# A graph network on eight cores: four row slots while loading, 33 steps of further tiles in the lent bank, a warm-up in three parts, a later copy of r

## The chip, the cores and the metric

The kernel runs on all eight cores of one Trainium2 chip as one launch. The time is the device time in microseconds of the slowest core; it is given as the median of several runs. Each core computes 256 of the 2048 output rows, but repeats the first two propagations for all rows, so the cores don't talk to each other.

## The reference

Four layers follow each other on x (2048 x 512) with the same matrix adj (2048 x 2048), each added to its input and normalised. Cut to what matters:

```python
x = _layernorm(x + _L0_gnn_ref(x, adj, adj), axis=-1)      # Coefficient2 @ adjacent_mat(adj) @ x
x = _layernorm(x + _L1_gnn_ref(x, adj, ...), axis=-1)      # attention over relation pairs
x = _layernorm(x + _L2_gnn_ref(x, adj, ...), axis=-1)      # quantised: adj @ quant(relu(quant(x) @ w))
x = _layernorm(x + _L3_gnn_ref(x, adj, ...), axis=-1)      # softmax over q k' at the entries of adj, then relu
```

adj is the sparse symmetric adjacency matrix with ones on its diagonal, scaled as D^-1/2 A D^-1/2. The kernel rebuilds the 0/1 pattern B of adj and works with B and row scales; alongside it checks that adj has the form that permits this (symmetric, of rank-one scale), and would branch to a general version otherwise.

## The kernel before

**Tiling.** P is 128, T is 16 row tiles, D is 512. All of B is kept in SBUF as fp16; a value matrix is kept as a pair of fp16 halves (high and low), so a product B x v takes two 512-column matmuls for each of the 16 x 16 pairs of tiles, 512 for one pass. Three passes follow: the first (v1, from x), the second (v2, from the first's result), the third (v3, after the quantised support) for the rows that the core needs.

**Loading, the row loop.** SyncE (SP) issues for each row tile k the 1 MB of adj (L402) and the 256 KB of x (L403), 1.31 MB together. adj rows go through three slots `stage[k % SLOTS]` of the arena; before row n is issued, SP waits until row n-3 is used (L394, `slot_free`: ScalarE's sum and VectorE's mask). Row 0 comes in two halves with semaphores of their own. For each row ScalarE sums it (`summed`, L557 for row 0, L563; the copy that this writes goes to `unread[k % 2]` and is not read), GpSimd makes the scale dz of three small instructions (L480 to L482), ScalarE writes the high half of v1 (`v1_high`, L569); VectorE makes the mask (`b_rows`, L777 for row 0, L768, L769) and, after the high half, the low one (`v1_low`, L790). These stand in each engine's program order row by row, so ScalarE's sum of row k+1 stands behind the high half of row k.

**TensorE (PE) in the row loop.** After 40 warm-up matmuls of 256 columns (L1384) comes row 0 (`first_block`, L1405, 14 matmuls, first all high and then all low halves), and the turn of r by two small matmuls (L1408). Then, for each row k, it waits for the low half `v1_low` and adds row k to the seven output tiles whose PSUM banks are resident (L1416, 14 matmuls). The eighth bank (RESIDENT, 7) is lent in turn to tiles 7, 8, 9 and 10: FILLERS lists (tile, first k, end k, row step after which it runs), 28 steps of two matmuls (L1393). When a tile's part is done, VectorE copies the bank to `part_sum` (`part_out`, L796), and PE's next tile in this bank waits for that copy. The first filler also waits for the copy of the turned r (L888), because r was turned into the same bank. VectorE makes that copy in row 1's turn, between the mask and the low half; SP waits for it after it has issued row 5 (L414), and stores r to DRAM, from where it is later broadcast to all partitions (`r_row`).

**After the row loop.** PE finishes tiles 7 to 15 (`product`, L1435), those of the lent bank from where their fillers ended. VectorE and ScalarE turn each finished tile into v2 (`first_out` L808, L810, `v2_high` L575, `v2_low` L815). After tile 7 VectorE takes statistics of the layer's weights (`weight_mean`, L823, L825); PE has a small matmul for their mean behind tile 10 (L1448), which waits for these, and one for the variance behind tile 11 (L1452). In between run the checks of adj (`symmetric`, `scaled`, `squared`), for which SP loads adj and its transpose through the slots of the row loop and a spare slot.

**Third pass.** PE transposes gathered rows (`turn_b`, L1552), ScalarE copies the halves of such a transpose to SBUF (`turned`, L663), and PE multiplies with them (L1535). VectorE normalises a finished tile (L1106, L1123), ScalarE writes its high half (`x3_high`, L667), VectorE its low one (`x3_low`, L1127), and PE transposes that pair (`turn_x`, L1573).

## Time and profile before

| | us |
|---|---|
| median of 3 runs | 378.58 (378.37 to 379.09) |
| the profiled execution's own time | 379.31 |
| its span on the slowest core, first to last instruction | 376.2 |
| spans of the eight cores | 373.9 to 376.2 |
| PE busy with matmuls | 360.1 (96% of the span) |
| VectorE, ScalarE, GpSimd busy | 274.2, 169.5, 75.3 |

The profile is that of core 7, the slowest, if nothing else is said. PE is TensorE's matmuls, PEld its weight loads, DVE VectorE, ACT ScalarE, POOL GpSimd, SP SyncE; L12 is line 12 of the kernel. The profiled execution took 3.1 us more than its span, and 0.73 more than the median. Matmuls overlap, so the ends of a run of them are modelled; their starts are compared.

### The profile page before, as it was taken

To read this page: it belongs to the slowest core of one execution; us is meant where nothing else is said; L and a number is where in the kernel's file an instruction comes from. 1 tells how busy PE (TensorE), PEld (TensorE's weight loads), DVE (VectorE), ACT (ScalarE), POOL (GpSimd) and SP (SyncE) were. 2 spreads that over 40 slices of the span, in tenths; PEclk is the share of its full clock that TensorE was granted. 3 is DMA by queue.
4 is the path that set the end of the run, shared out by engine and by line. 5 is a ranking of instruction groups with operands and counts; after the bars stand their busy time and mean duration, and the time that the engine had idled before them with its cause. 6 is when DMAs were issued, how large, how long until landed. Compare 5 with 4: busy or idle time off the path is not lost.

```text
span 376.2 us, 5494 instructions; the slowest of 8 cores (373.9 to 376.2 us)
## 1 busy us (share of the span) xinstructions
PE 360.1 (96%) x2059; PEld 178.4 (47%) x2059; DVE 274.2 (73%) x556; ACT 169.5 (45%) x228; POOL 75.3 (20%) x139
## 2 busy tenths in 40 slices
PE   6698999999999999999999999999998999999994
PEld 4233444344444444444444445554455757555542
DVE  1476766569988648899988767896568867497684
ACT  3565567533252613565654344423435354342440
POOL 6222322320000004022321121101247323101001
PEclk9699999999999999999999999999999999999998
DMA  6999999990035553667544304014546940000001
GB/s 156 331 297 309 331 321 338 331 338 38 0 106 195 182 169 105 177 173 231 153 106 139 122 28 140 29 36 134 189 148 223 306 144 28 3 0 2 0 3 57
DMA packets 16349, 57.54 MB, mean 153 GB/s; under 512 B 2217, under 2 KB 3009, under 8 KB 13250
## 3 DMA queue, kind: packets, MB, share of 16 engines
q1 hardware_dynamic: 12530, 45.12, 39.0%
q0 software_dynamic: 1344, 7.87, 6.1%
q10 hardware_dynamic: 2448, 4.20, 2.9%
q8 instruction: 16, 0.26, 0.3%
q14 instruction: 11, 0.09, 0.1%
HBM read 52.45 MB, written 4.73 MB: 152 GB/s over the span
## 4 chain that ended last, share of the span: by engine, by line
PE 72%; ACT 8%; DMA 6%; DVE 5%; POOL 5%; issue 3%; SPq 0%; ACTq 0%; POOLq 0%; DVEq 0%
PE psum L1435 37%; PE psum L1535 13%; DMA arena<-in_adj 6%; ACT big L563 5%; PE psum L1468 3%; PE psum L1622 3%; POOL small L481 2%; PE psum L1416 2%; PE psum L1405 2%; PE psum L1660 1%; PE psum L1596 1%; PE psum L1585 1%; PE psum L1674 1%; PE psum L1552 1%; POOL small L480 1%
## 5 line engine op out<-in xcount | busy, mean ns | idle before, releaser
L1435 PE MATMUL psum<-big 128*128 128x512 f16 x744 | 165.4, 379 | 0.0
L1435 PEld LDWEIGHTS psum<-big 128*128 128x128 f16 x744 | 71.9, 98 | 83.1
L1535 PE MATMUL psum<-big 128*128 128x512 f16 x256 | 58.7, 379 | 0.8 <-ACT big L663 0.8
L1416 PE MATMUL psum<-big 128*128 128x512 f16 x210 | 47.9, 380 | 2.1 <-DVE big L790 1.8
L1535 PEld LDWEIGHTS psum<-big 128*128 128x128 f16 x256 | 24.2, 98 | 26.8 <-issue 1.0
L494 POOL TENSOR_SCALAR small<-small 128x1 f32<-128x1 f32 x16 | 11.2, 697 | 118.7 <-DVE small L924 118.7
L1416 PEld LDWEIGHTS psum<-big 128*128 128x128 f16 x210 | 19.5, 98 | 29.7 <-DVE big L790 8.0
L611 ACT ACTIVATE arena<-psum,small 128x512 f32<-128x512 f32 x16 | 11.0, 689 | 47.0 <-PE psum L1468 47.0
L563 ACT ACTIVATE big<-arena 128x2048 f32<-128x2048 f32 x15 | 28.5, 1897 | 2.2 <-DMA arena<-in_adj 2.2
L790 DVE SCALAR_TENSOR_TENSOR big<-arena,small,big 128x512 f16<-128x512 f32 x16 | 12.0, 750 | 20.5 <-ACT big L569 20.5
L575 ACT ACTIVATE big<-arena,small 128x512 f16<-128x512 f32 x16 | 11.5, 722 | 34.0 <-DVE arena L810 26.3
L582 ACT ACTIVATE arena<-arena,small 128x2048 f32<-128x2048 f32 (+15 forms) x16 | 19.1, 1194 | 13.5 <-DVE arena L877 13.5
L931 DVE SCALAR_TENSOR_TENSOR arena<-psum,small,arena 128x512 f32<-128x512 f32 x16 | 12.0, 749 | 15.9 <-PE psum L1435 15.9
L569 ACT ACTIVATE big<-arena,small 128x512 f16<-128x512 f32 x16 | 11.6, 724 | 23.6 <-POOL small L482 23.6
L877 DVE SCALAR_TENSOR_TENSOR arena<-arena,small 128x2048 f32<-128x2048 f32 (+15 forms) x16 | 21.4, 1345 | 0.0
L541 POOL TENSOR_SCALAR small<-small 128x1 f32<-128x1 f32 x10 | 5.9, 587 | 72.2 <-DVE small L924 49.1
L584 ACT ACTIVATE arena<-arena,small 128x2048 f32<-128x2048 f32 (+15 forms) x16 | 19.3, 1205 | 0.5
L769 DVE TENSOR_SCALAR_CACHE_REDUCE big<-arena 128x1920 f16<-128x1920 f32 (+14 forms) x15 | 18.2, 1211 | 0.0
L923 DVE BATCH_NORM_STATS2 small<-arena 128x6 f32<-128x512 f32 x24 | 16.7, 694 | 0.8
L615 ACT ACTIVATE big<-arena,small 128x512 f16<-128x512 f32 x16 | 11.5, 719 | 11.2 <-DVE arena L950 11.2
L1468 PE MATMUL psum<-arena,big 128*128 128x512 f16 x64 | 16.4, 379 | 0.1
L870 DVE SCALAR_TENSOR_TENSOR arena<-arena 128x2048 f32<-128x2048 f32 (+9 forms) x10 | 13.8, 1392 | 3.3 <-DMA arena<-in_adj 3.3
(258 smaller groups left out, 483.5 us busy)
## 6 DMA issues: line engine op xcount, KB each, us to landing
arena<-in_adj SPq DMA_DIRECT2D x16, 1024.0 KB, 8.8
arena<-in_x SPq DMA_DIRECT2D x16, 256.0 KB, 9.2
x_scratch<-arena ACTq DMA_DIRECT2D x16, 256.0 KB, 4.2
arena<-in_adj SPq DMA_DIRECT2D x3, 512.0 KB, 6.8
arena<-row_scratch SPq DMA_DIRECT2D x1, 1024.0 KB, 11.7
arena<-in_adjT SPq DMA_DIRECT2D x1, 1024.0 KB, 11.9
big<-in_L_w SPq DMA_DIRECT2D x1, 1024.0 KB, 13.6
arena<-in_W_k SPq DMA_DIRECT2D x1, 1024.0 KB, 7.3
```

Of the source, the lines that this page charges most:

```text
L563: act.activation(unread[k % 2], stage[k % SLOTS], ACT.Copy, accum_out=row_sum[:, k:k + 1])\
L582: act.activation(part, part, ACT.Square, bias=mem.minus_half).then_inc(S("squared"), 1)
L584: act.activation(part, part, ACT.Square, bias=minus_quarter, accum_out=miss[:, i:i + 1])\
L769: dve.tensor_scalar(B[:, k, k * P:N], stage[k % SLOTS][:, k * P:N], 0.0, 0.0, ALU.not_equal, ALU.add, accum_out=count[:, k:k + 1]).then_in ...
L790: dve.scalar_tensor_tensor(v1[:, k, 1, :], x[:, k, :], dz[:, k:k + 1], v1[:, k, 0, :], ALU.mult, ALU.subtract).then_inc(S("v1_low"), 1)
L870: dve.scalar_tensor_tensor(turned_slot(i), turned_slot(i), 1.0, plain_slot(i), ALU.mult, ALU.not_equal, accum_out=asym[:, i:i + 1]).then_i ...
L877: dve.scalar_tensor_tensor(plain_slot(i), plain_slot(i), r[:, i:i + 1], r_row[:, i * P:N], ALU.mult, ALU.mult, accum_out=rho_sum[:, i:i + ...
L923: chained(dve.bn_stats(stats, buf))
L1416: last = pe.matmul(psum[:, j, :], B[:, k, j * P:(j + 1) * P], v1[:, k, h, :], start=(k == 0 and h == 0), stop=(k == T - 1 and h == 1), ski ...
L1435: last = pe.matmul(psum[:, bank(s), :], B[:, k, i * P:(i + 1) * P], v[:, k, h, :], start=(k == first and h == 0), stop=(k == T - 1 and h = ...
L1468: last = pe.matmul(psum[:, 6 + m % 2, :], qT[m % 2][:, k, :], wq8[:, k, :], start=(k == 0), stop=(k == K4 - 1))
L1535: last = pe.matmul(psum[:, bank(THIRD + t), :], b_turned(t, k), v3[:, k, h, :], start=(k == 0 and h == 0), stop=(k == T - 1 and h == 1), s ...
```

## The change

The row loop gets slots of its own number: rows 0 to 15 go through four, the fourth in SBUF space that was the second `unread` buffer; all sums now write to one `unread` buffer. Loads after the rows use three slots again, counted from their own beginning, and the spare one as before. SP's wait for the copied r stands behind the issue of row 6 instead of 5, and VectorE makes this copy in row 2's turn instead of row 1's. FILLERS holds 33 steps: 5, 8, 10 and 10 for tiles 7 to 10, where it held 4, 8, 10 and 6, and the first starts after row 1 instead of row 0. The warm-up has three parts: 40 matmuls as before, 14 when the first half of row 0 has landed, 17 when its mask is made. In the third pass, at m == OWN, two lines of ScalarE's order are exchanged: the copy of the next transpose's first half comes before the high half of tile 1.

```diff
-SLOTS = 3
+SLOTS, ROW_SLOTS = 3, 4
-WARM_UP = 40
+WARM_UP = (40, 14, 17)
-FILLERS = (((7, 0, 1, 0), (7, 1, 2, 1), (7, 2, 3, 2), (7, 3, 4, 3)),
-           ((8, 0, 2, 4), (8, 2, 4, 5), (8, 4, 6, 6), (8, 6, 8, 7)),
-           ((9, 0, 2, 8), (9, 2, 4, 9), (9, 4, 6, 10), (9, 6, 8, 11), (9, 8, 10, 12)),
-           ((10, 0, 2, 13), (10, 2, 6, 14)))
+FILLERS = (((7, 0, 2, 1), (7, 2, 3, 2), (7, 3, 4, 3), (7, 4, 5, 4)),
+           ((8, 0, 3, 5), (8, 3, 6, 6), (8, 6, 8, 7)),
+           ((9, 0, 2, 8), (9, 2, 5, 9), (9, 5, 7, 10), (9, 7, 10, 11)),
+           ((10, 0, 2, 12), (10, 2, 5, 13), (10, 5, 10, 14)))
-    unread = [pair_b[:, 4 * b:4 * b + 4].rearrange("p k h d -> p (k h d)").bitcast(FP32) for b in range(2)]
+    unread, fourth = (pair_b[:, 4 * b:4 * b + 4].rearrange("p k h d -> p (k h d)").bitcast(FP32) for b in range(2))
-    stage = [carve(32768 + 8192 * s, [N], FP32) for s in range(SLOTS)]
+    stage = [carve(32768 + 8192 * s, [N], FP32) for s in range(SLOTS)] + [fourth]
     def slot(n):
 
+        if n < CHECK:
+            return n % ROW_SLOTS
         if n < SPARE:
-            return n % SLOTS
-        if n == SPARE:
-            return SLOTS
-        return slot(n - SLOTS - 1)
+            return (n - CHECK) % SLOTS
+        return ROW_SLOTS if n == SPARE else slot(n - SLOTS - 1)
 
     def slot_before(n):
 
-        return n - SLOTS if n < SPARE else n - SLOTS - 1
+        return max((i for i in range(n) if slot(i) == slot(n)), default=-1)
...
-                elif n >= SLOTS:
+                elif slot_before(n) >= 0:
                     for name, value in slot_free(slot_before(n)):
                         sp.wait_ge(S(name), value)
...
-                if n == SLOTS + 2:
+                if n == SLOTS + 3:
 
                     sp.wait_ge(S("r_turned"), 1)
...
                 if m == OWN:
                     xT_out(0)
+                    turned(m + 1, 0)
                     x3_high(1)
-                    turned(m + 1, 0)
                     turned(m + 1, 1)
                     xT_out(m - 1)
...
                 b_rows(k)
-                if k == 1:
+                if k == 2:
                     dve.wait_ge(S("r_psum"), 1)
                     dve.tensor_copy(r_turned, psum[0:T, HT - 1, 0:P]).then_inc(S("r_turned"), 1)
                 v1_low(k)
...
             pe.wait_ge(S("ident_f"), 1)
-            for n in range(WARM_UP):
-                pe.matmul(psum[:, 0, 0:2 * P], ident[:], mem.mean_matrix[:].bitcast(FP16), start=True, stop=True)
+            for count, (name, value) in zip(WARM_UP, (("ident_f", 1), ("first_half", 16), ("B_made", 1))):
+                pe.wait_ge(S(name), value)
+                for n in range(count):
+                    pe.matmul(psum[:, 0, 0:2 * P], ident[:], mem.mean_matrix[:].bitcast(FP16), start=True, stop=True)
```

The remaining lines of the diff write `stage[slot(k)]` and `rows_in{slot(k)}` where `k % SLOTS` stood, and `unread` where `unread[k % 2]` stood.

## Rows read from the trace of the kernel before

**Rows 1.** List of cores (span, clock); PE timeline of cores 0 and 5

```profile
core 0: 373.9 us, clock 0.991
core 5: 376.1 us, clock 0.995
core 7: 376.2 us, clock 0.988
...
79.35 4.91 PE L1435 MATMUL psum<-big 128*128 128x512 f16 x22
...
80.64 3.62 PE L1435 MATMUL psum<-big 128*128 128x512 f16 x16
```

**Rows 2.** Table of stretches: length, busy us of PE, PEld, DVE, ACT, POOL; clock, DMA, GB/s

```profile
60.00:70.00 10.00, 10.00 (x46) 4.16 (x45) 6.04 (x11) 7.20 (x9) 1.96 (x6) 1.00 1.00 336
```

**Rows 3.** PE timeline: start us, length us, line, count [idle before <- releaser]

```profile
13.12 6.11 PE L1405 MATMUL psum<-big 128*128 128x512 f16 x14 [4.88 <-ACT big L569]
...
36.49 3.19 PE L1416 MATMUL psum<-big 128*128 128x512 f16 x14 [0.96 <-DVE big L790]
...
78.27 3.19 PE L1416 MATMUL psum<-big 128*128 128x512 f16 x14
81.29 15.70 PE L1435 MATMUL psum<-big 128*128 128x512 f16 x72
96.83 0.28 PE L1448 MATMUL psum<-small,mean_matrix 128*128 128x1 f32 x2
```

**Rows 4.** Timeline of ScalarE and VectorE, rows 5, 11 and 15

```profile
31.46 1.91 ACT L563 ACTIVATE big<-arena 128x2048 f32<-128x2048 f32 x1 [0.90 <-DMA arena<-in_adj]
...
55.97 1.90 ACT L563 ACTIVATE big<-arena 128x2048 f32<-128x2048 f32 x1
...
59.35 0.72 ACT L569 ACTIVATE big<-arena,small 128x512 f16<-128x512 f32 x1 [1.39 <-POOL small L482]
...
60.17 0.75 DVE L790 SCALAR_TENSOR_TENSOR big<-arena,small,big 128x512 f16<-128x512 f32 x1 [1.72 <-ACT big L569]
...
72.50 1.90 ACT L563 ACTIVATE big<-arena 128x2048 f32<-128x2048 f32 x1
```

**Rows 5.** Timeline of the first rows: mask, high half, copy of r, issue of row 5

```profile
9.49 1.22 DVE L777 TENSOR_SCALAR_CACHE_REDUCE big<-arena 128x1024 f16<-128x1024 f32 x1
...
17.66 0.72 ACT L569 ACTIVATE big<-arena,small 128x512 f16<-128x512 f32 x1 [1.40 <-POOL small L482]
...
19.58 0.28 DVE L888 COPY arena<-psum 16x128 f32<-16x128 f32 x1 [3.03 <-PE psum L1408]
...
22.74 0.33 SPq L402 DMA_DIRECT2D arena<-in_adj  x1
```

**Rows 6.** Timeline of ScalarE on cores 0 and 5: the sum of row 5

```profile
29.56 1.89 ACT L563 ACTIVATE big<-arena 128x2048 f32<-128x2048 f32 x1
...
30.15 1.89 ACT L563 ACTIVATE big<-arena 128x2048 f32<-128x2048 f32 x1
```

**Rows 7.** Timeline of VectorE after the row loop: bank copy, end of the weight statistics

```profile
78.47 0.69 DVE L796 COPY big<-psum 128x512 f32<-128x512 f32 x1 [1.01 <-PE psum L1393]
...
94.78 0.26 DVE L825 BATCH_NORM_AGGREGATE small<-small 128x2 f32<-128x24 f32 x1
```

**Rows 8.** Timeline of the third pass around the exchanged lines

```profile
285.60 0.63 ACT L667 ACTIVATE arena<-arena 128x512 f16<-128x512 f32 x1 [0.72 <-DVE arena L1123]
...
287.29 1.89 PE L1535 MATMUL psum<-big 128*128 128x512 f16 x8 [0.85 <-ACT big L663]
...
292.23 0.69 DVE L1127 TENSOR_TENSOR arena<-arena 128x512 f16<-128x512 f32 x1 [0.70 <-ACT arena L667]
...
293.36 0.61 PE L1573 MATMUL psum<-ident,arena 128*128 128x128 f16 x8
```

**Rows 9.** Table of stretches for PE alone: length, PE busy, granted clock, DMA, GB/s

```profile
12.00:13.00 1.00, 0.00 (x0) 0.62 1.13 328
...
19.00:20.00 1.00, 0.55 (x3) 0.96 1.03 348
```

More of the change, by code:

```diff
@@ L401, in _ @@
                 elif n < T:
-                    sp.dma_start(stage[n % SLOTS], a["adj"][n * P:(n + 1) * P, :]).then_inc(arrived, 16)
+                    sp.dma_start(stage[slot(n)], a["adj"][n * P:(n + 1) * P, :]).then_inc(arrived, 16)
                     sp.dma_start(x[:, n, :], a["x"][n * P:(n + 1) * P, :]).then_inc(S(f"x_in{n % 8}"), 16)
@@ L556, in summed @@
                         act.wait_ge(*((S("rows_in0"), landed(0)) if b else (S("first_half"), 16)))
-                        act.activation(unread[0][:, half], stage[0][:, half], ACT.Copy, accum_out=half_sums[:, b:b + 1])\
+                        act.activation(unread[:, half], stage[0][:, half], ACT.Copy, accum_out=half_sums[:, b:b + 1])\
                             .then_inc(S("half_sum"), 1)
                     return
-                act.wait_ge(S(f"rows_in{k % SLOTS}"), landed(k))
+                act.wait_ge(S(f"rows_in{slot(k)}"), landed(k))
                 if k >= 2:
                     act.wait_ge(S("row_sum"), k - 1)
-                act.activation(unread[k % 2], stage[k % SLOTS], ACT.Copy, accum_out=row_sum[:, k:k + 1])\
+                act.activation(unread, stage[slot(k)], ACT.Copy, accum_out=row_sum[:, k:k + 1])\
                     .then_inc(S("row_sum"), 1)
@@ L764, in b_rows @@
             def b_rows(k):
-                dve.wait_ge(S(f"rows_in{k % SLOTS}"), landed(k))
+                dve.wait_ge(S(f"rows_in{slot(k)}"), landed(k))
                 if k:
-                    dve.tensor_scalar(B[:, k, 0:k * P], stage[k % SLOTS][:, 0:k * P], 0.0, None, ALU.not_equal)
-                dve.tensor_scalar(B[:, k, k * P:N], stage[k % SLOTS][:, k * P:N], 0.0, 0.0, ALU.not_equal, ALU.add,
+                    dve.tensor_scalar(B[:, k, 0:k * P], stage[slot(k)][:, 0:k * P], 0.0, None, ALU.not_equal)
+                dve.tensor_scalar(B[:, k, k * P:N], stage[slot(k)][:, k * P:N], 0.0, 0.0, ALU.not_equal, ALU.add,
                                   accum_out=count[:, k:k + 1]).then_inc(S("B_made"), 1)
```

## The prediction

> **What bounds the kernel now.** I read the per-core list first, then the stretch table of the loading stage, then the rows of TensorE (PE), ScalarE and VectorE there. The per-core list beside the first product outside the row loop (L1435) says where the differences between cores arise: core 0 enters L1435 at 79.35 and spans 373.9, core 5 at 80.64 and 376.1 [rows 1], core 7 at 81.29 and 376.2 [rows 1, 3]. What follows takes 294.55, 295.46 and 294.91, so the end follows that moment nearly one to one. The stretch table shows PE busy for 10.00 of the 10 us from 60 to 70 and the DMA engines at 1.00 and 336 GB/s [rows 2]. The loading stage thus has two rivals for the bound, PE and the arrival of rows.
>
> The price of one 512-column matmul is 15.54/72 = 0.2158 us: the 72 of L1435 from 81.29 to the matmul of L1448 at 96.83 [rows 3]. A step of the row loop is 14 of them, 3.02 us, and each filler step 2 more. Rows are paced by a loop over two engines: ScalarE sums row 11 at 55.97, waits 1.39 for GpSimd's scale, writes the high half at 59.35, and only then may sum the next; VectorE's low half ends at 60.17 + 0.75 = 60.92, so a row is ready 4.95 us after its sum starts [rows 4]. From row 5 (31.46) to row 15 (72.50) that is 4.10 us per row [rows 4]. Row 5 itself waited 0.90 for its DMA [rows 4], which was issued only at 22.74 [rows 5]. Between steps PE starves a little: 0.96 us before 36.49 is the longest [rows 3].
>
> **Part 1, four slots and the later copy of r.** VectorE copies r in row 1's turn, and there sat 3.03 us until PE had turned r at 19.58 [rows 5]; PE's first block started at 13.12 and ran 6.11 us [rows 3]. So row 1's low half started behind it, about 19.8, though its high half was there at 17.66 + 0.72 = 18.38 [rows 5], and row 2's slot came free late: the late issue at 22.74. The copy after row 2 and a fourth slot each remove that. Row 1 is then ready at 18.38 + 0.75 = 19.13, and I take the 0.90 wait of row 5 as gone. In steady state the fourth slot gives nothing: DMA and ScalarE's loop both run at about 4 us per row, and no further slot shortens 4.10. Bounds: 0 (the wait stays) to 0.90. Queue order: SP's wait for the copied r now stands behind row 6, which itself waits for row 2; the copy is done 0.3 us after row 2's mask, so what is queued behind SP's wait (row 7) isn't held. PE's first filler also waits for that copy; row 2's mask ends some 2.3 us after 19.13, and the filler comes only after step 1's 3.02 us. The single unread buffer adds no wait.
>
> **Part 2, five more filler steps while loading.** 10 matmuls, 2.16 us, move from after step 15 into the loop. PE's timeline there: row 5 ready at 30.56 + 4.95 = 35.51; steps 5 to 15 are 154 matmuls and 28 filler steps 56, 210 in all, 45.32 us; so step 15 ends at 80.83. The other limit, row 15 at 71.60 + 4.95 + 3.02 = 79.57, is earlier: from step 5 on PE no longer starves, and this is the end of what filling can give. Against 81.29 that is 0.46 earlier with 2.16 less left to do: **2.62 us** on core 7. On core 0 row 5 had no such wait: from 29.56 [rows 6] the same steps give 79.83, 0.48 later than now, since its idle time is filled, with 2.16 less left: 1.68. Core 5 comes from 30.15 [rows 6] to 80.42, 0.22 earlier than now: 2.38.
>
> **What is late next.** L1448 waits for the mean of the weights on VectorE. That chain begins with the copy of the lent bank at 78.47, just after step 14's filler, and ends at 94.78 + 0.26 = 95.04 [rows 7], 16.77 us after step 15 starts at 78.27 [rows 3]. PE now arrives 3.02 + 15.54 = 18.56 after that start; with 62 instead of 72 matmuls it is there after 16.40. So it waits 0.37, with the semaphore about **0.43 us**. Both ends hang on the same moment, so this doesn't depend on how the loading goes. Bounds 0.2 to 0.6. After it the second pass and what follows shift as a whole, as the near-equal remainders above say [rows 1].
>
> **Part 3, warm-up.** 31 matmuls of 256 columns are added, 3.3 us at the high level of the clock and 6.7 at the low one (halves of 0.2158 and of 6.11/14 = 0.436). The 17 of the last part can't start before the first row's mask at 10.7 [rows 5] and stand in front of the first block: done at 12.6 at the high level, at 14.4 at the low one. Cover: PE waits until 13.12 anyway, and the block isn't needed before row 1 is ready at 19.13. At the high level it lasts 3.02 instead of 6.11, but ends then in a wait; at the low one it ends near 20.5. Neither moves the end: if step 1 starts at 19.13, it and its filler are done at 23.01, and steps 2 to 15, 258 matmuls, would then be done at 78.7 without a wait, 2.1 us ahead of the 80.83. That is the slack of everything before step 2. Value taken: 0, bounds 0 to +1.8 (the rival below).
>
> **Part 4, the swap on ScalarE in the third pass** (the order of two lines, not in the change's name). PE waits 0.85 us at 287.29 for the second transposed half, whose copy stood behind the conversion at 285.60, idle 0.72 for VectorE before it [rows 8]. Swapped, the copy (1 us) starts at 284.88, and the 0.85 goes. But the conversion then starts 0.28 later, and VectorE's chain behind it too. PE's transposes at 293.36 need its low half, ready at 292.92 [rows 8]: 0.44 of slack. Moved, PE must wait there until 293.24. Gain 0.12; bounds 0 to 0.44.
>
> **Sum.** Core 7: 2.62 - 0.43 + 0.12 = 2.3, to 373.9; core 5: 2.38 - 0.31 = 2.07, to 374.0; core 0: 1.37, to 372.5. The cores draw together and the slowest goes from 376.2 to just above 374.0: **2.1 us less**. The profiled execution took 379.31 with 3.1 around its span, so 377.2 for one like it; it was 0.73 above the median of the runs, and from 378.58 the sum gives **376.5**. With the bounds (swap +0.32, wait -0.2 or +0.2, row wait +0.43): 375.4 to 377.2.
>
> **Rival 1, the clock falls between the first block and step 1.** The granted clock was 0.62 in 12 to 13, at 0.50 (1.2 GHz) through the first block, and 0.96 in 19 to 20 [rows 9]: PE had idled 4.88 us before 13.12, and had then worked through the whole block before the level rose. A wait of 0.96 didn't lower it: the 14 matmuls behind it took 3.19 us [rows 3]. With the warm-up the block ends near 16.5 and PE idles 2.6 us until 19.13, between these two. If the clock falls there and stays low for all that step 1 brings, its 18 matmuls take 7.85 instead of 3.88, 3.97 more, of which 2.1 are slack: +1.8. If it is low for half of that, nothing. Where it decides: above 2.1 us of loss on the slowest core. Then 376.5 + 0.9 to 1.8, about 377.7. The Trainium skill ("TensorE: Matmul & The Clock Gate", section on oscillation) says that a PE that stalls for data between groups of matmuls falls back to the low level and starts each group cold. By it the new gap would be hit on every core, while the trace shows one longer and one shorter gap and leaves 2.6 us open. By the same page's first part the added warm-up would be worth up to 3 us, the difference of the two levels over the block; by the rows it is worth nothing, since row 1 isn't there.
>
> **Rival 2, slower: the fourth row in the queue holds up those ahead of it.** If the DMA engines serve queued rows side by side, a further row of 1.31 MB delays rows 1 to 5 by up to 1.31/0.336 = 3.9 us; each microsecond is one at the end, since row 5 sets PE's start. It decides from some 3 us on: step 15 would end at 80.83 + 3.9, and the time be 376.5 + 3.9 = 380.4. Half of it gives 378.5, as now. Against it: the engines were busy throughout with two rows queued [rows 2], and row 5's wait followed a late issue, not a full queue.
>
> **Rival 3, it doesn't do what it says.** Rows go on arriving late on the slowest core (wait of 0.90 kept, others of this size elsewhere), so the fillers push the steps behind them: 0.4 to 1.3 us of the 2.1 are lost, 377.4; with the full loss of the moved 2.16 us the time stays at 378.4.
>
> **How the numbers follow.** Forecast with its bounds 0.64; rival 1 0.14; rival 3 0.14 (a third of it without a measurable change); rival 2 0.08, half of it slower. 0.2% is 0.76 us, about what can be told from no change. Faster: 0.64 + 0.12 + 0.09 = 0.85, put at 0.84; same 0.10; slower 0.06. The range takes in the forecast's bounds and rival 1's usual price, 375.4 to 378.0, and leaves out rival 2 and the end of rival 3.
>
> **What would show it.** Right: no DMA wait at row 5; no wait of PE on VectorE's low half from step 5 on; L1435 entered within 79.8 to 80.9 on all cores with 62 matmuls to L1448; a new wait there of 0.4; no wait for the transposed half in the third pass, and one of about 0.5 at the transposes after it. Wrong: a granted clock of 0.50 after 19 us with step 2 starting past 25; row 1's sum later than 14.3; a wait at L1448 above 1 us, which would say that VectorE's chain, not PE, now sets the first pass.

## The result and the profile after

The changed kernel takes 0.9973 of the time of the one before, 95% interval 0.9963 to 0.9984: 377.84 us against 379.04 (medians). By the ratio that is about 1.0 us less, where 2.1 us less were forecast. On a second chip, as the measure of the experiments, it gave 0.9979 [0.9966, 0.9993]. Executions that are some per cent longer and in which the cores of one die show a lower granted clock (here two of eleven, 392.18 and 405.42 us) are left out of every ratio.

The list of cores after the change (span, mean granted clock), three of eight:

```profile
core 0: 373.9 us, clock 1.000
core 3: 374.7 us, clock 0.998
core 6: 374.1 us, clock 0.999
```

The profiled execution took 377.69, of which 3.0 lie outside its span. The slowest span went from 376.2 [rows 1] to 374.7, and the slowest core is another one. Core 0 has the span that it had [rows 1]. Its PE timeline (start, length, line, count [idle before <- releaser]; the line numbers of PE are 2 higher than before):

```profile
11.48 2.03 PE L1386 MATMUL psum<-mean_matrix,ident 128*128 128x256 f16 x17 [0.87 <-DVE big L777]
13.82 3.18 PE L1407 MATMUL psum<-big 128*128 128x512 f16 x14 [0.32 <-ACT big L569]
...
18.69 3.18 PE L1418 MATMUL psum<-big 128*128 128x512 f16 x14 [1.36 <-DVE big L790]
...
34.86 3.19 PE L1418 MATMUL psum<-big 128*128 128x512 f16 x14 [0.38 <-DVE big L790]
37.90 1.46 PE L1395 MATMUL psum<-big 128*128 128x512 f16 x6
39.26 3.20 PE L1418 MATMUL psum<-big 128*128 128x512 f16 x14
...
51.75 3.20 PE L1418 MATMUL psum<-big 128*128 128x512 f16 x14 [0.23 <-DVE big L790]
...
67.30 1.03 PE L1395 MATMUL psum<-big 128*128 128x512 f16 x4
68.53 3.20 PE L1418 MATMUL psum<-big 128*128 128x512 f16 x14 [0.20 <-DVE big L790]
...
81.06 13.54 PE L1437 MATMUL psum<-big 128*128 128x512 f16 x62
94.86 0.38 PE L1450 MATMUL psum<-small,mean_matrix 128*128 128x1 f32 x2 [0.26 <-DVE small L825]
```

These answer to [rows 1, 3]. The first block lasts 3.18 instead of 6.11. Step 5 starts at 34.86, and the 210 matmuls up to the product at 81.06 would take 45.32. So 0.88 us of waits lie in between, where the forecast had none. Two of them show, at 51.75 and 68.53: PE has done its filler and waits for VectorE's low half, L790. The wait at L1450 is there as forecast. In what follows I call this difference **the waits behind step 5**. It is 0.87 to 0.89 on each of the eight cores, so it is no accident of one of them.

From start to start the place of the waits can be read. Step 9 begins 16.89 after step 5, and the 76 matmuls in between are 16.40: 0.49 late, of which 0.08 was already there at step 6 (39.26). Step 13 begins 33.67 after step 5, and the 152 matmuls are 32.80: 0.87 late. From there to the product it is 12.53 for 58 matmuls, which are 12.52. So the whole loss is the lateness of row 13: PE waits for rows 9 and 13 and for none behind.

What the low half waited for is on GpSimd, among the three small operations per row that make the scale (L480 to L482, before the high half of a row). The GpSimd timeline of core 0, from rows 6, 9, 12 and 13:

```profile
36.31 0.96 POOL L481 TENSOR_TENSOR small<-small 128x1 f32<-128x1 f32 x1
...
48.58 0.53 POOL L480 TENSOR_SCALAR small<-small 128x1 f32<-128x1 f32 x1 [2.87 <-ACT big L563]
...
60.91 0.22 POOL L480 TENSOR_SCALAR small<-small 128x1 f32<-128x1 f32 x1 [2.87 <-ACT big L563]
61.21 0.57 POOL L481 TENSOR_TENSOR small<-small 128x1 f32<-128x1 f32 x1
...
65.22 1.31 POOL L481 TENSOR_TENSOR small<-small 128x1 f32<-128x1 f32 x1
```

L480 takes 0.22 and L481 0.57, except in four rows of each core (6, 7, 9 and 13), where one of them takes 0.38 to 1.32; together they are 1.60 us too long on the mean of the cores. Without that, rows would be 4.01 apart and the eight from row 5 to row 13 take 32.1, within PE's 32.80; with the 1.60, the last of it in row 13 itself, that is 33.7. VectorE at the time of the longest, same core:

```profile
64.48 0.69 DVE L796 COPY big<-psum 128x512 f32<-128x512 f32 x1 [0.77 <-PE psum L1395]
65.09 1.02 DVE L768 TENSOR_SCALAR big<-arena 128x1664 f16<-128x1664 f32 x1
66.02 0.55 DVE L769 TENSOR_SCALAR_CACHE_REDUCE big<-arena 128x384 f16<-128x384 f32 x1
...
67.72 0.75 DVE L790 SCALAR_TENSOR_TENSOR big<-arena,small,big 128x512 f16<-128x512 f32 x1 [1.14 <-ACT big L569]
```

VectorE's copy of the lent bank waits 0.77 for the filler behind step 11 (three steps, the last of tile 9; before it had two, and the copy came a row later), and so the first mask (L768) starts 0.13 ahead of GpSimd's L481. L481 ends at 66.53, 0.42 after the mask's end at 66.11. The row is 0.74 late, and PE waits for it. In rows 6 and 9 a moved or waiting copy puts the mask there too; in row 7 it is five small operations of VectorE (L855 to L859), as in the kernel before. The kernel before had the same sign, smaller and in another row, which I did not look at; on its core 7, GpSimd and VectorE:

```profile
70.15 0.71 POOL L480 TENSOR_SCALAR small<-small 128x1 f32<-128x1 f32 x1 [2.87 <-ACT big L563]
...
69.70 1.08 DVE L768 TENSOR_SCALAR big<-arena 128x1792 f16<-128x1792 f32 x1
```

On the mean of its cores GpSimd lost 0.98 us in that way. From the sum of row 5 to that of row 15 core 7 takes 41.68 us now (29.45 to 71.13) where it took 41.04 [rows 4]. Core 7's wait of row 5 for its DMA [rows 4, 5] is gone; core 3 has one of 0.24 there that it did not have. Behind row 5 no core waits for a row of adj any more, where before core 2 waited 0.54 (row 12), core 4 0.28 (row 11) and core 5 0.74 (row 13).

In the third pass the wait at L1535 [rows 8] is gone, and a smaller one came at the transposes (PE, core 0):

```profile
281.21 0.62 PE L1575 MATMUL psum<-ident,arena 128*128 128x128 f16 x8
...
291.06 0.62 PE L1575 MATMUL psum<-ident,arena 128*128 128x128 f16 x8 [0.35 <-DVE arena L1127]
...
293.69 5.40 PE L1587 MATMUL psum<-big,arena 128*128 128x256 f16 x48
```

On core 3, the slowest, something not in the forecast comes on top, in the second pass and at the start of the third. VectorE waits for a row that is loaded again, and PE waits behind ScalarE's copy L604 and later for VectorE's low half:

```profile
155.56 1.63 DVE L870 SCALAR_TENSOR_TENSOR arena<-arena 128x1408 f32<-128x1408 f32 x1 [2.08 <-DMA arena<-in_adj]
...
159.51 1.04 PE L1470 MATMUL psum<-arena,big 128*128 128x512 f16 x4 [0.52 <-ACT big L604]
...
282.02 0.62 PE L1575 MATMUL psum<-ident,arena 128*128 128x128 f16 x8 [0.23 <-DVE arena L1127]
```

Core 4 has such waits too (0.29 and 0.30), core 0 one of 0.16, core 7 one of 0.13, the others none. In the kernel before they are on cores 1, 5 and 7 (0.22, 0.86 and 0.25). From run to run they are on other cores.

### The profile page after: what moved, and what is told of

Its sections match the earlier page's. It is cut to its first block, busy times and chain, and to the rows that moved or that the text cites. A ratio compares the mean times of both kernels' runs of the same rounds, so it can differ in the third digit from the quotient of the medians.

```text
span 374.7 us, 5556 instructions; the slowest of 8 cores (373.0 to 374.7 us)
## 1 busy us (share of the span) xinstructions
PE 361.6 (96%) x2090; PEld 181.6 (48%) x2090; DVE 274.2 (73%) x556; ACT 169.5 (45%) x228; POOL 74.8 (20%) x139
## 4 chain that ended last, share of the span: by engine, by line
PE 63%; DVE 5%; ACT 2%; DMA 2%; POOL 2%; issue 1%; ACTq 0%; POOLq 0%; DVEq 0%
PE psum L1437 33%; PE psum L1537 11%; PE psum L1470 4%; PE psum L1624 3%; DMA arena<-in_adj 2%; PE psum L1662 1%; PE psum L1587 1%; PE psum L1598 1%; PE psum L1676 1%; PE psum L1554 1%; PE psum L1575 1%; PE psum L1462 1%; PE psum L1767 1%; POOL small L542 1%; PE psum L1752 1%
## 5 line engine op out<-in xcount | busy, mean ns | idle before, releaser
L1437 PE MATMUL psum<-big 128*128 128x512 f16 x734 | 163.3, 379 | 0.0
L1537 PE MATMUL psum<-big 128*128 128x512 f16 x256 | 58.7, 379 | 0.0
L1418 PE MATMUL psum<-big 128*128 128x512 f16 x210 | 47.8, 379 | 3.8 <-DVE big L790 3.8
L494 POOL TENSOR_SCALAR small<-small 128x1 f32<-128x1 f32 x16 | 9.3, 584 | 117.8 <-DVE small L924 117.8
L790 DVE SCALAR_TENSOR_TENSOR big<-arena,small,big 128x512 f16<-128x512 f32 x16 | 12.0, 752 | 22.4 <-ACT big L569 22.4
L563 ACT ACTIVATE big<-arena 128x2048 f32<-128x2048 f32 x11 | 20.9, 1900 | 0.7 <-DMA arena<-in_adj 0.7
L541 POOL TENSOR_SCALAR small<-small 128x1 f32<-128x1 f32 x10 | 5.9, 586 | 71.7 <-DVE small L924 48.5
L1395 PE MATMUL psum<-big 128*128 128x512 f16 x66 | 16.5, 379 | 0.0
```

The costliest lines, as they stand in the source:

```text
L563: act.activation(unread, stage[slot(k)], ACT.Copy, accum_out=row_sum[:, k:k + 1])\
L790: dve.scalar_tensor_tensor(v1[:, k, 1, :], x[:, k, :], dz[:, k:k + 1], v1[:, k, 0, :], ALU.mult, ALU.subtract).then_inc(S("v1_low"), 1)
L1395: last = pe.matmul(psum[:, RESIDENT, :], B[:, k, i * P:(i + 1) * P], v1[:, k, h, :], start=(k == 0 and h == 0), stop=(k == till - 1 and h ...
L1418: last = pe.matmul(psum[:, j, :], B[:, k, j * P:(j + 1) * P], v1[:, k, h, :], start=(k == 0 and h == 0), stop=(k == T - 1 and h == 1), ski ...
L1437: last = pe.matmul(psum[:, bank(s), :], B[:, k, i * P:(i + 1) * P], v[:, k, h, :], start=(k == first and h == 0), stop=(k == T - 1 and h = ...
L1537: last = pe.matmul(psum[:, bank(THIRD + t), :], b_turned(t, k), v3[:, k, h, :], start=(k == 0 and h == 0), stop=(k == T - 1 and h == 1), s ...
```

## The experiments

Theory A: the filler moves VectorE's copy, the copy moves the first mask onto GpSimd's scale, and GpSimd waits for the mask; this makes the waits behind step 5. All runs are compared by means over the eight cores of their profiled execution: step 5's start, the waits behind it, the product's start (the first matmul outside the row loop), the rest from there to the end, and the excess of GpSimd's L480 and L481 over 0.22 and 0.57. The ratio is to the kernel before, on the same chip. Chips differ in when row 1 arrives, by some 0.6 us in step 5's start, so the columns of waits and rest are the ones to compare. The rest is from spans listed to 0.1 us and good to about 0.02. Each row is one execution, and that of the kernel before is a long one: its cores span 375.08 on the mean, against 374.73 over the 20 executions of that kernel in the second chip's ratio. So differences to its row overstate the gain.

| kernel | step 5 | waits | product | rest | GpSimd excess | ratio |
|---|---|---|---|---|---|---|
| before | 35.31 | 2.30 | 80.34 | 294.73 | 0.98 | 1 |
| changed | 34.70 | 0.87 | 80.90 | 292.90 | 1.60 | 0.9973 |
| changed, second chip | 34.65 | 0.87 | 80.85 | 292.80 | 1.60 | 0.9979 |
| copy late | 35.31 | 0.43 | 81.07 | 293.19 | 0.22 | 0.9949 |
| masks that sum | 34.97 | 0.23 | 80.53 | 292.94 | 0 | 0.9959 |
| copy and mean late | 34.84 | 0.43 | 80.60 | 292.42 | 0.26 | 0.9953 |
| masks and mean | 34.88 | 0.23 | 80.43 | 292.41 | 0 | 0.9951 |
| short warm-up | 34.78 | 0.87 | 80.97 | 292.83 | 1.58 | 0.9970 |
| old fillers | 34.86 | 2.03 | 79.62 | 294.52 | 0.97 | 0.9982 |
| no swap | 35.28 | 0.87 | 81.47 | 293.21 | 1.54 | one run |
| before + fillers | 35.80 | 1.16 | 82.28 | 293.27 | 1.60 | 0.9988 |
| before + slots | 35.58 | 2.31 | 80.62 | 295.11 | 0.74 | 0.9992 |
| before + masks that sum | 34.88 | 1.70 | 79.31 | 294.73 | 0.06 | 0.9995 |
| before + slots + masks | 34.79 | 1.24 | 78.76 | 294.76 | 0 | 0.9965 |

**The changed kernel again.**

> The changed kernel itself once more, on the chip of the other experiments, as their measure. The waits behind step 5 (from the start of step 5 to the start of the first product outside the row loop, less 210 matmuls at 0.2158 us) should again be 0.87 us on every core, with the four long GpSimd operations of rows 6, 8, 10 and 13 or their neighbours, whichever chip it is. Theory A (GpSimd stretched by VectorE's first mask costs 0.44 of these 0.87): the ratio to the kernel before lies 0.0012 above that of the copy moved behind the masks, so about 0.996. Rival B (that copy's place is worth nothing at the end): the same 0.995 as there.

0.9979 [0.9966, 0.9993], waits of 0.87 to 0.89 on all eight cores, the four long operations as on the first chip. The waits belong to the kernel, not to a chip. The ratio is above both values named, 0.996 and 0.995, and its interval leaves out both; these were counted from the ratio of the next run, which is from another chip. So it decides nothing between theory A and rival B.

**The copy of the lent bank behind the next row's masks.**

```diff
                 b_rows(k)
+                for n, job in enumerate(FILLERS):
+                    if job[-1][3] == k - 2:
+                        part_out(n)
...
-                for n, job in enumerate(FILLERS):
-                    if job[-1][3] == k - 1:
-                        part_out(n)
+            for n, job in enumerate(FILLERS):
+                if job[-1][3] > T - 3:
+                    part_out(n)
```

> The changed kernel, but VectorE copies the lent bank after the next row's masks instead of ahead of them. Theory A (a GpSimd scale that falls together with VectorE's first mask is held up by it, and the copies, which wait for PE's fillers, push that mask into it): the scale's instructions of rows 6, 9 and 13 come back from 0.96, 0.53 and 1.31 to 0.57, 0.22 and 0.57 us, the sums of row 5 and row 15 lie 40.3 to 40.6 us apart instead of 41.68, PE no longer waits at steps 9 and 13, step 15 ends about 0.8 earlier (79.6 to 80.5 on the cores), and the time is about 0.8 us under the changed kernel's, ratio to before 0.995. Rival B (with 33 steps PE's own work, not GpSimd, sets the end of the loop, or the reading of the bank itself holds GpSimd up): step 15 ends where it does now (80.4 to 81.4), ratio 0.997; if the copies hold GpSimd up, the long instructions move with them.

0.9949 [0.9934, 0.9963], as theory A had it. But the product starts at 80.5 to 81.3 on the cores, which is what rival B named, and the sums of rows 5 and 15 lie 40.8 apart on the mean, a little more than theory A's 40.3 to 40.6. Row 5 came later on that chip; the kernel before was slower there as well (380.08), and the changed kernel did not run there. So the columns say more than the ratio: GpSimd's excess falls from 1.60 to 0.22, and the long operations do not move with the copies, as rival B would have them; the waits fall from 0.87 to 0.43. Of these, 0.25 are new: the filler behind step 5 now waits for the copy. PE, core 0 (its lines are 3 higher here):

```profile
35.58 3.20 PE L1421 MATMUL psum<-big 128*128 128x512 f16 x14 [0.38 <-DVE big L790]
39.02 1.47 PE L1398 MATMUL psum<-big 128*128 128x512 f16 x6 [0.25 <-DVE big L796]
...
68.82 3.19 PE L1421 MATMUL psum<-big 128*128 128x512 f16 x14
...
81.34 13.54 PE L1440 MATMUL psum<-big 128*128 128x512 f16 x62
```

**The first masks in the form that also sums.**

```diff
-  dve.tensor_scalar(B[:, k, 0:k * P], stage[slot(k)][:, 0:k * P], 0.0, None, ALU.not_equal)
+  dve.tensor_scalar(B[:, k, 0:k * P], stage[slot(k)][:, 0:k * P], 0.0, 0.0, ALU.not_equal, ALU.add,
+                    accum_out=wstats[:, k:k + 1])
```

> VectorE's first mask of each row takes the form that also sums, as its second one does; the sums go to a buffer that nobody reads. The copies of the lent bank stay where they are. Theory A: only the form without a sum stretches GpSimd's scale, so no operation of L480 and L481 is longer than 0.66 us after row 5, the waits behind step 5 fall from 0.87 to 0.2, and the time is 0.5 to 0.8 us below the changed kernel's on this chip (ratio to before lower by 0.0013 to 0.0021). Rival C (the stretch comes from two engines working at the same moment, whatever the form): the four long operations stay, the waits stay at 0.87, and the time is the same or up to 0.3 us longer, since each mask now ends with a read of its sum (0.08 us, 15 rows).

0.9959 [0.9946, 0.9972] against 0.9979 on the same chip: 0.0020, or 0.76 us. Rival C fell. VectorE and then GpSimd of core 0 in rows 13 and 14:

```profile
64.11 0.69 DVE L797 COPY big<-psum 128x512 f32<-128x512 f32 x1 [1.22 <-PE psum L1396]
64.72 1.88 DVE L768 TENSOR_SCALAR_CACHE_REDUCE big<-arena 128x1664 f16<-128x1664 f32 x1
...
67.65 2.01 DVE L768 TENSOR_SCALAR_CACHE_REDUCE big<-arena 128x1792 f16<-128x1792 f32 x1
```

```profile
64.39 0.57 POOL L481 TENSOR_TENSOR small<-small 128x1 f32<-128x1 f32 x1
...
68.09 0.22 POOL L480 TENSOR_SCALAR small<-small 128x1 f32<-128x1 f32 x1 [2.87 <-ACT big L563]
68.39 0.57 POOL L481 TENSOR_TENSOR small<-small 128x1 f32<-128x1 f32 x1
```

Row 13's mask takes 1.88 us instead of 1.02. Row 14's starts 0.44 ahead of GpSimd's scale and lies over all of it, yet L480 and L481 take their 0.22 and 0.57. No operation of L480 or L481 is long on any core. The waits behind step 5 are 0.23; 0.19 of them are already there at step 6, where the slower mask makes VectorE's low half 0.11 later. So the same mask, 0.86 us slower, makes the kernel 0.76 faster (the intervals of the two ratios are 0.5 us to each side).

**Copy late, and the matmul of the weights' mean 8 matmuls later.**

```diff
-                product(i - HT, i, v1, None, range(first, T), "p1_done", first)
-                if i == HT + 2:
+                product(i - HT, i, v1, None, range(first, HT if i == HT + 3 else T), "p1_done", first)
+                if i == HT + 3:
...
-                if i == HT + 3:
+                    product(i - HT, i, v1, None, range(HT, T), "p1_done", first)
```

> The copy of the lent bank behind the next row's masks, as in the run before, and in addition the matmul that takes the mean of the weights moved from between tiles 10 and 11 to the middle of tile 11's product, 8 matmuls (1.7 us) later. Theory A: waits behind step 5 of 0.43 as with the copy alone; no wait for VectorE's part of the mean; from the start of the product outside the row loop to the end 0.4 to 0.55 us less than in the changed kernel (292.9 on the mean of its cores, so 292.4); in all 0.9 to 1.0 us below the changed kernel on this chip. Rival D (a wait of 0.27 us that only shifts a full TensorE: the gain is given back at the second pass, where rows are waited for): the part after the product's start is shorter by less than 0.2, and the time 0.4 below.

0.9953 [0.9939, 0.9968], 0.0026 or 1.0 us below the changed kernel on that chip. The rest is 292.42, 0.38 below that of the changed kernel there (292.80), just short of the 0.4 to 0.55. Rival D fell: the wait for the mean was a loss of its own.

**The old fillers in the changed kernel.** FILLERS as in the kernel before, but its first two steps joined after row 1.

> The changed kernel with the 28 filler steps of before in place of its 33; slots, warm-up and ScalarE's order as changed. By theory A the five steps bring what leaves the part behind, 1.6 us (2.16 less the new wait's 0.54), less what the loading stage grows by, 0.3 to 0.6: without them the part from the product's start to the end is 294.4 on the mean, the product starts at 80.2 to 80.7, the waits behind step 5 are 2.0 to 2.3, and the ratio is 0.0026 to 0.0034 above the changed kernel's (0.9973 and 0.9979), 0.9995 to 1.001. Rival: a filler step in the loop delays the rows by as much as it saves, the product starts at 79.4, and the ratio is 0.997 to 0.998, the changed kernel's own.

0.9982 [0.9972, 0.9991], between the two. The rest is as theory A had it, 294.52, but the product starts at 79.62, earlier than I expected and nearly at the rival's 79.4. So the five steps bring 1.6 to 1.7 us behind the loading stage and take 1.2 to 1.3 in it (1.4 when counted from step 5): 0.2 to 0.4 net. The forecast has no such price for the fillers alone; its 1.8 (the mean of cores 7, 5 and 0, less the new wait) counts the earlier rows of part 1 as well. Without the 0.87 of waits the five steps would have taken 0.56 (45.32 less the 44.76 from step 5 to the product here). The other 0.6 or so of the change come from slots, warm-up and swap together. PE, core 0; its largest wait is 0.45, and the smaller ones make 2.03 with it:

```profile
72.14 3.19 PE L1418 MATMUL psum<-big 128*128 128x512 f16 x14 [0.45 <-DVE big L790]
...
79.92 15.70 PE L1437 MATMUL psum<-big 128*128 128x512 f16 x72
95.46 0.28 PE L1450 MATMUL psum<-small,mean_matrix 128*128 128x1 f32 x2
```

**The fillers alone, the slots alone.** One run gives the kernel before the 33 fillers. Another gives it the four slots with r's copy after row 2, and leaves its warm-up, its 28 fillers (the first two joined) and its order.

> The kernel before with the 33 filler steps only (three slots, copy of r in row 1's turn, 40 warm-up matmuls, no swap). Theory A (the moved work is worth 2.16 less the new wait of 0.3 to 0.4 behind the loop, and the loop ends later as its idle is filled and VectorE's copies disturb the scale): what follows step 15 is 1.75 shorter than before (292.7 to 293.8), step 15 ends at 80.5 to 82.0, ratio 0.9965 to 0.9985. Rival (the fillers gain nothing without the fourth slot): step 15 ends 1.7 later than before, ratio 0.999 to 1.001.

0.9988 [0.9977, 0.9998]: near the rival's, and so is the product's start. The rest does fall, by 1.5, but the product starts at 82.28, 1.9 later than before and later than in any other run; 0.5 of that is there at step 5, 1.45 come behind it. Rows come late in this run, row 5 on five cores by 0.47 to 1.23 and row 12 on four. That the missing fourth slot is the reason is not shown, since the next run, on the same chip, has it and late rows too. ScalarE's sums on core 4:

```profile
32.04 1.92 ACT L563 ACTIVATE big<-arena 128x2048 f32<-128x2048 f32 x1 [1.23 <-DMA arena<-in_adj]
...
61.94 1.91 ACT L563 ACTIVATE big<-arena 128x2048 f32<-128x2048 f32 x1 [0.82 <-DMA arena<-in_adj]
```

> The kernel before with the four row slots and the copy of r after row 2 only (28 filler steps, the first two of them together after row 1; 40 warm-up matmuls; no swap). Theory A (the slots take away the waits of single rows for their DMA, which only the slow cores had): no DMA wait after row 3, step 15 ends at 79.0 to 79.8 on all cores instead of 79.35 to 81.29, what follows stays at 294.4 to 295.5, the time falls by 1.0 to 1.5 us, ratio 0.996 to 0.9975. Rival (rows are paced by ScalarE and GpSimd anyway, and the gain comes from the fillers): step 15 ends as before, ratio 0.999 to 1.001.

0.9992 [0.9982, 1.0001], a miss of theory A's number, and of its sign: with four slots rows still come late. On core 4, the slowest with 377.7, ScalarE waits for rows 5, 7, 12 and 15, 1.4 us in all, the rows are 4.25 apart, and the product starts at 82.03:

```profile
60.70 1.91 ACT L563 ACTIVATE big<-arena 128x2048 f32<-128x2048 f32 x1 [0.73 <-DMA arena<-in_adj]
```

Core 5 waits 0.53 at row 7. In the other runs with four slots no core waits behind row 6. Why it is otherwise here, on the chip with the slowest kernel before, is open.

**Without the swap.** The two lines of ScalarE's third pass in the old order.

> The changed kernel without the exchange of the two lines of ScalarE. Theory A (behind the 0.85 us that the exchange takes away stands the next conversion, 0.1 later): PE waits 0.85 us for the transposed half in the third pass and not for the low half after it; from the end of step 15 to the end of the span the cores take 0.1 us longer than in the changed kernel (mean 293.0 instead of 292.9). Rival (the whole 0.85 was saved): mean 293.7.

378.83 in one run. PE, core 0:

```profile
281.27 0.62 PE L1575 MATMUL psum<-ident,arena 128*128 128x128 f16 x8
...
285.36 1.89 PE L1537 MATMUL psum<-big 128*128 128x512 f16 x8 [0.84 <-ACT big L663]
...
294.05 5.40 PE L1587 MATMUL psum<-big,arena 128*128 128x256 f16 x48
```

From the first to the last of these lines it is 12.78 us, in the changed kernel 12.48 (281.21 to 293.69, above), the same on every core. The swap gives 0.30, between theory A's 0.1 and the rival's whole 0.85.

**The old warm-up.** `WARM_UP = (40, 0, 0)` in the changed kernel.

> The changed kernel with the warm-up of before (40 matmuls, the two further parts left out). The prediction's value, nothing: the first block takes 4.7 to 6.1 us again, ends at 18 to 19.5, and step 1 starts with row 1 or up to 0.5 later; step 5 starts within 0.1 of the changed kernel's on this chip, and the time is within 0.2 us of it. Rival E (the block's end now holds up r's turn, step 1 and with them the rows behind): step 5 starts 0.3 to 0.6 later and the time is 0.3 to 0.6 longer, as the run with the slots alone hints, whose step 5 started at 35.58 on the mean against 35.3 in the two runs that had the long warm-up.

0.9970 [0.9954, 0.9986], step 5 at 34.78 against 34.65: the 31 matmuls shorten the first block, as above, but are worth nothing that can be measured. Rival E fell.

**Two limits, one at a time and together.** The masks that sum in the kernel before, without and with the four slots.

> The kernel before with nothing but its first masks in the form that also sums (sums unread). Theory A: the three to five long GpSimd operations per core that the trace of before shows (0.55 to 1.44 us in all, 0.98 on the mean) had been part of its 4.10 us per row; without them rows 5 to 15 come 4.00 apart, and since that kernel's TensorE waits for rows, the product outside the row loop starts 0.7 to 1.0 earlier: ratio 0.9974 to 0.9982. Rival F: the summing form takes VectorE 1.88 us for 1664 elements where the other takes 1.02, and with two masks, a low half and a copy in a row's turn VectorE is busy for 3.9 of 4.0 us; it becomes what paces the rows, and the ratio is 1.000 to 1.002.

0.9995 [0.9985, 1.0005]. Neither theory A nor rival F: seven cores enter the product between 78.39 and 79.74 (before: 79.35 to 81.29), so VectorE is no new bound. But core 6 enters at 81.63. ScalarE there:

```profile
35.43 1.91 ACT L563 ACTIVATE big<-arena 128x2048 f32<-128x2048 f32 x1 [1.30 <-DMA arena<-in_adj]
...
60.79 1.92 ACT L563 ACTIVATE big<-arena 128x2048 f32<-128x2048 f32 x1 [1.06 <-DMA arena<-in_adj]
```

The slowest core is one with late rows, and the time is that of the slowest core. Over all executions in the ratio, the mean of the eight spans falls by 0.45 against the kernel before on that chip, the slowest span by 0.08.

> The kernel before with the four slots, the copy of r after row 2 and the first masks in the summing form (sums unread); fillers, warm-up (40 matmuls) and ScalarE's order as before. Each of the two alone left the time as it was (0.9992 and 0.9995). Theory G, two limits that each set the slowest core, late rows and long GpSimd operations, so that only both together show: rows 5 to 15 come 4.00 apart on all eight cores, no wait for a DMA above 0.5 us behind row 5, the product outside the row loop starts at 78.5 to 79.6 on every core and the ratio is 0.9970 to 0.9982. Rival: the two do not depend on each other, and the ratio is the product of both, 0.9985 to 0.999.

0.9965 [0.9953, 0.9978], better than the number of theory G. All eight cores enter the product between 78.49 and 79.06, rows 5 to 15 are 4.02 us apart, and no DMA is waited for behind row 5. Alone the two gave 0.9992 and 0.9995; together 1.3 us, no less than the whole change under study, without one more filler. Over all executions in the ratios, the mean of the eight spans falls by 0.90 (slots alone 0.14, masks alone 0.45), and the slowest core is 0.56 above that mean (slots alone 1.25, masks alone 1.47, the kernel before 1.1 to 1.4). So what both together bring is more than the sum above all on the slowest core. That each of the two removes its own lateness is shown for the masks, but not for the slots: rows were late in the run that has them alone. The spans of its slowest cores:

```profile
core 4: 373.8 us, clock 0.991
...
core 7: 373.9 us, clock 0.987
```

**The two edits together.** The changed kernel with the masks that sum and the mean taken later.

> The changed kernel with two edits that were each tried: VectorE's first mask in the form that also sums (its sums unread), and the mean of the weights taken 8 matmuls later; the copies of the lent bank stay in their place. Theory A, the two add: no GpSimd operation of the loading stage longer than 0.66 us, waits behind step 5 of 0.23, no wait for the mean, 292.4 from the product's start to the end on the mean of the cores; ratio to before 0.0033 below that of the changed kernel (0.9973 and 0.9979 so far), so 0.994 to 0.995. Rival: the earlier second pass waits for its rows, and only one of the two is kept: 0.996.

0.9951 [0.9938, 0.9964], within the forecast 0.994 to 0.995 only by its interval. Waits 0.23 and rest 292.41 are as expected. It is the fastest version by the sum of its terms, and not to be told from copy and mean late (0.9953) or, on another chip, copy late alone (0.9949).

## Why the prediction was wrong

**The step that failed** is in part 2: "from step 5 on PE no longer starves". It compared PE's end, 80.83, with the end that row 15 allows, 79.57, and took the row's pace of 4.10 us as something that the fillers leave alone. Both were wrong. The slack of 1.26 is there only at the end, behind the five filler steps of step 14. By the forecast's own figures there was none at steps 9 and 13: four rows at 4.10 are 16.40 and so are PE's 76 matmuls, eight rows are 32.80 and so are its 152. And the pace does not stay: the new fillers move VectorE's copies, the first mask meets GpSimd's scale, and the pace becomes 4.17 us, unevenly, so that row 13 comes 0.87 us later than PE could take it. Those are the waits on every core. Taking away what GpSimd waits for, with everything else kept, brought the waits to 0.23 and the time down by 0.76. With the measured 1.0 that makes 1.8 of the 2.1; the remaining 0.3 is within the ratios' intervals (0.4 us and more to each side).

Of the 1.3 us between 376.5 and 377.84, another part is no fault of a step: the kernel before had 379.04 in the comparison, 0.46 more than the median of three from which the forecast was counted.

**The base of the sum.** Core 7 and core 5, on which the 2.1 rests, fell by 2.8 and 3.0, more than forecast; core 0, said to win 1.37, won nothing, and core 3 became 0.5 slower. Cores 5 and 7 were the slowest of that one execution, with a row late by DMA or by the second pass's waits; such lateness wanders from core to core, so the slowest core of the new execution is not theirs. Over the runs on the second chip the slowest span falls by 0.98 on the mean (375.94 to 374.96), the mean of the eight cores by 0.77 (374.73 to 373.96).

**What was right.** The wait for the weights' mean: 81.06 to 94.86 is 13.80, 62 matmuls are 13.38, so 0.42 where 0.43 was forecast (another 0.1 went into restarting behind it). The rest of the program: forecast 2.16 - 0.43 + 0.12 = 1.85 less, measured 294.73 - 292.90 = 1.83. That the two agree so closely is luck: the swap was put at 0.12 and gave 0.30, inside its bounds, so with the 0.1 of the restart the terms as measured make 1.93, which the second chip gives (294.73 - 292.80); on the first, cores 3 and 4 lost the difference in the second pass. The wait of 0.85 did go, and one of 0.35 came where it was expected. Part 1: row 5's wait went on core 7, and with it the later ones on other cores, though the run with the slots alone had such waits again. Part 3 at nothing: so it is.

**The rivals.** Rival 1 occurred on one core and cost nothing. Table of stretches of cores 4 and 0 (length, then busy time of PE, PEld, DVE, ACT, POOL; granted clock, DMA, GB/s):

```profile
16.00:19.00 3.00, 1.00 (x6) 0.40 (x6) 1.62 (x3) 2.44 (x2) 0.39 (x2) 1.00 1.03 344
19.00:20.00 1.00, 1.00 (x5) 0.37 (x4) 1.00 (x1) 0.20 (x2) 0.55 (x2) 0.74 0.92 330
20.00:24.00 4.00, 4.00 (x13) 1.55 (x12) 3.04 (x6) 2.61 (x3) 0.97 (x4) 0.64 0.98 340
```

```profile
19.00:20.00 1.00, 1.00 (x7) 0.41 (x6) 1.00 (x1) 0.82 (x2) 0.02 (x1) 1.00 0.86 272
```

Core 4 idled 2.00 us before step 1, was granted 1.2 GHz for part of it, and took 4.87 us over it instead of 3.18 (the clock column's 0.74 and 0.64 are means); its step 5 starts at 34.75, with the others, since the loss of 1.7 lies inside the slack of 2.1. The other seven cores kept 2.4 GHz after waits of 1.36 to 2.56. The rule of the Trainium skill ("TensorE: Matmul & The Clock Gate", section on oscillation) that the prediction weighed, each group cold after a stall for data, held on one core of eight; the Trainium skill draws it there from a kernel whose waits for data were longer than these. In the other runs the clock fell on up to five cores of eight after waits of 1.96 to 2.96 and stayed on others after 2.86, so the length of the wait alone does not tell them apart. Rival 2 did not occur: row 1 is summed at 12.9 to 13.6, before at 13.3 to 14.3. Rival 3 had the size (0.4 to 1.3 lost) and half of the mechanism, fillers that push the steps behind them; but rows were late by GpSimd, not by the DMA that it named.

**Open.** Why one core or other waits 0.2 to 0.9 us for reloaded rows in the second pass, and whether more slots there would help, was not tried; the cores with the longest rest (5 before; 3 and 4 after) are those with the longest of these waits.

## What to carry to other kernels

Work put into an engine's idle time moves what other engines do for it: follow the hand-over of each added step (here a copy out of the bank) to whatever then runs at the same moment, before calling the idle time free. Look in the trace for one operation whose length varies (0.22 and 0.71, 0.57 and 1.31) and ask what ran beside it. Compare the two limits of a loop at every step and not at its end alone: here they were 1.26 us apart at the end and equal at steps 9 and 13. And where the time is that of the slowest of eight cores, look at the mean of the cores as well: the masks that sum took 0.45 off the mean and 0.08 off the slowest.

## What the runs showed of the hardware

A GpSimd operation of 0.57 us on 128x1 numbers took up to 1.31 beside VectorE's fp32 to fp16 mask without a sum: it ended 0.42 after the mask, which had started 0.13 before it. Beside the summing form of the mask (1.88 us for 1664 columns instead of 1.02) it took 0.57, also where that mask had started first, and so it did beside VectorE's copy out of the bank (64.11 and 64.39 above). Over the 14 profiled executions and all their cores L481 runs 1792 times. In the 74 cases in which the mask without a sum was running when it started, it took 0.78 to 1.32; in the 1716 in which neither that mask nor the low half L790 ran beside it, 0.57 or 0.58. The form that is fast for VectorE is the one that holds GpSimd up. The other two, of 1.01 and 1.20, started beside the low half, which reads two tensors in SBUF; here in row 2 of core 6 of the kernel before with masks that sum (GpSimd, then VectorE, whose lines are 1 higher):

```profile
19.95 1.01 POOL L481 TENSOR_TENSOR small<-small 128x1 f32<-128x1 f32 x1
...
19.80 0.73 DVE L791 SCALAR_TENSOR_TENSOR big<-arena,small,big 128x512 f16<-128x512 f32 x1
```

The Trainium skill ("SBUF — State Buffer", section "Who interferes with whom") says that VectorE in its modes that use two ports takes a port pair shared with GpSimd for the whole instruction, that the one which comes second is blocked, and that tensor_scalar can enter such a mode, though not in the form that also writes its accumulator. The traces agree in what they show: 1.31 against 0.57, and in the four kernels with the form changed no long operation but the one of 1.01, which began beside the low half.
